# GpSimd's turn in an expert step: the low part of the rows ahead of the mixing's work

## What was changed

In each expert step, GpSimd's list now has `experts` (the low part, and every eighth step the gather) in front of the mixing's parts of that step. The start of `acc` moves from step 82 to step 81 of its batch's mixing, so that it still stands ahead of the first gather, which is at step 82. The other engines' lists are as they were.

```diff
-AT_GATES, AT_INIT = 77, 82
+AT_GATES, AT_INIT = 77, 81
...
             def phase(f, par, left, old):
                 for s in range(STEPS):
+                    experts(f, s, old)
                     for ahead_by, b, t, more in timeline(f, s, left):
                         mixer(b, t, more, (ahead_by % 2) ^ par)
-                    experts(f, s, old)
```

## The computation

```python
h = _L0_tok_ref(x, ...)                      # (8, 375, 256): layer norm, linear, relu
h = h + _L0_attn_ref(_layernorm(h), ...)
h = h + _L0_ffn_ref(_layernorm(h), ...)

# mixing, per batch, over the 375 rows; h has 32 states for each of 256 channels
def step(h, xt):
    d_t, b_t, c_t, u_t = xt
    h = h * jnp.exp(d_t[:, :, None] * A_T[None]) + b_t[:, None, :] * u_t[:, :, None]
    y = jnp.einsum('bdn,bn->bd', h, c_t)
    return (h, y)
out = (y + u * D_param) @ W_out.T

# experts: T = 375 rows a batch, 8 experts, hidden width 1024
weights = probs * (probs > 0.5)              # probs = sigmoid(x @ Wg + bg)
h = relu(einsum('td,edh->eth', x, W1) + b1)
expert_out = einsum('eth,ehd->etd', h, W2) + b2
combined = einsum('te,etd->td', weights, expert_out)
```

## Where the time went without the edit

| | |
|---|---|
| time, median of 3 runs | 1407.61 us (1407.28 to 1408.67) |
| the profiled execution's own time | 1409.29 us |
| its span | 1407.4 us |
| TensorE matmul busy | 1260.6 us, 90% |
| VectorE busy | 1109.6 us, 79% |
| ScalarE busy | 1096.8 us, 78% |
| GpSimd busy | 1076.2 us, 76% |

### One profiled run, no edit

How to read it: one execution, slowest core, us unless ns; L and a number is a source line. 1 busy time by engine, 2 the same in 40 slices (tenths; PEclk the granted TensorE clock), 3 DMA queues, 4 the chain that set the end, 5 groups by cost and what they waited for, 6 DMA issues and landing times. The chain is left out here.

```text
span 1407.4 us, 27487 instructions
## 1 busy us (share of the span) xinstructions
PE 1260.6 (90%) x8572; PEld 906.1 (64%) x8572; DVE 1109.6 (79%) x1975; ACT 1096.8 (78%) x2021; POOL 1076.2 (76%) x1054
## 2 busy tenths in 40 slices
PE   6456566989999999999899998999999999999997
PEld 4234334667767676767677776777676776777775
DVE  3787769999899989997999799998999799920000
ACT  2786856778878888788888887888888888966674
POOL 1365555978788878897899888887888789975554
PEclk8657677999999999999999999999999999999999
DMA  8475523433243424432443244342434244400000
GB/s 262 115 241 146 165 59 93 114 94 99 73 118 94 106 67 116 101 100 59 117 128 89 75 100 119 86 104 68 112 102 99 56 105 109 105 1 12 1 1 12
DMA packets 99000, 134.57 MB, mean 96 GB/s; under 512 B 9700, under 2 KB 96167, under 8 KB 98846
## 3 DMA queue, kind: packets, MB, share of 16 engines
q1 hardware_dynamic: 92286, 122.23, 33.8%
q10 hardware_dynamic: 6560, 10.49, 2.3%
HBM read 128.84 MB, written 3.84 MB: 94 GB/s over the span
## 5 line engine op out<-in xcount | busy, mean ns | idle before, releaser
L611 PE MATMUL O<-w_hi,fa 128*128 128x256 f16 x3072 | 576.7, 273 | 36.0 <-POOL fa L1359 35.2
L1359 POOL TENSOR_TENSOR fa<-fa 128x375 f16<-128x375 f32 x512 | 448.5, 889 | 119.9 <-ACT fa L830 118.6
L1161 DVE TENSOR_TENSOR_SCAN V<-decay,V 128x375 f32<-128x375 f32 x492 | 457.7, 930 | 32.5 <-ACT decay L809 32.0
L828 ACT ACTIVATE fa<-Z,hb_s,zs 128x375 f32<-128x375 f32 x512 | 344.3, 672 | 150.2 <-PE Z L597 149.3
L1347 POOL TENSOR_TENSOR y<-y,hs 128x750 f32<-128x750 f32 x224 | 369.7, 1650 | 86.9 <-DVE hs L1174 86.9
L611 PE MATMUL O<-w_lo,fa 128*128 128x256 f16 x1536 | 418.5, 272 | 0.0
L611 PEld LDWEIGHTS O<-w_hi,fa 128*128 128x128 f16 x3072 | 300.4, 98 | 112.3 <-POOL fa L1359 55.4
L830 ACT ACTIVATE fa<-Z,hb_s,zs 128x375 f16<-128x375 f32 x512 | 345.0, 674 | 2.4 <-PE O L611 2.4
L809 ACT ACTIVATE decay<-dl,chan_s 128x374 f32<-128x374 f32 x512 | 284.0, 614 | 6.8 <-DVE V L1161 6.0
L1150 DVE TENSOR_TENSOR V<-brow,V 128x375 f32<-128x375 f32 x512 | 268.8, 525 | 16.6 <-DMA brow<-bc_kept 16.6
L1174 DVE TENSOR_TENSOR hs<-crow,V 128x375 f32<-128x375 f32 x492 | 262.5, 534 | 2.0 <-DMA crow<-bc_kept 1.5
(11 more groups left out here) (172 smaller groups left out, 1034.6 us busy)
## 6 DMA issues: line engine op xcount, KB each, us to landing
brow<-bc_kept SPq DMA_DIRECT2D x256, 187.5 KB, 3.1
crow<-bc_kept SPq DMA_DIRECT2D x256, 187.5 KB, 3.1
x_tok<-in_x SPq DMA_DIRECT2D x42, 125.0 KB
xu<-in_x_t SPq DMA_DIRECT2D x21, 250.0 KB, 3.4
fa<-in_w ACTq DMA_DIRECT2D x4, 1024.0 KB, 5.7
w_hi<-in_w ACTq DMA_DIRECT2D x3, 1024.0 KB, 5.2
w_lo<-in_w ACTq DMA_DIRECT2D x3, 1024.0 KB, 5.6
out<-fa SPq DMA_DIRECT2D x8, 375.0 KB
```

The lines of the kernel that those rows point to most:

```text
L611: last = mm(O[:, b, cols], hp[hq][:, s % HR, t * P:t * P + 128], w2p[wp][:, e, j, :], start=(j == 0 and n == 0 and t != 1), stop=(j == HJ ...
L828: fn(h32[:, s % HR, :], Z[:, s % ZR, 0:T], ACT.Relu, **args)
L1161: v.tensor_tensor_scan(kept, decay[:, n % DR, h, :], drv[:, h, :], 0.0, ALU.mult, ALU.add).then_inc(S["scan_done"], 1)
L1359: g.tensor_tensor(hp[1][:, s % HR, 0:T], h32[:, s % HR, :], hp[0][:, s % HR, 0:T], ALU.subtract).then_inc(S["lo_done"], 1)
```

## Measured

Run time went up by 1.2%.

| | before | after |
|---|---|---|
| time, median of 4 runs | 1407.55 us (1407.28 to 1408.67) | 1425.57 us (1423.86 to 1427.24) |
| ratio to before | | 1.0124, 95% interval 1.0108 to 1.0140 |
| span of the profiled execution | 1407.4 us | 1425.4 us |
| TensorE matmul busy | 1260.6 us | 1272.5 us |

A forecast was written before the change was run, and what follows sets the result against it. TensorE was taken to bound the kernel between 240 and 1240 us, busy for 96%. Seven batches at 1.8 us give 12.6 us, less where VectorE alone sets the pace: 1395.5 us, range 1380 to 1409 us.

The forecast's parts named there:

- The low part's wait shrinks: TensorE's waits for GpSimd's low part, about 4.5 us a batch, were to fall by 1.8 us in each of seven batches.
- The additions may come later at no cost: In GpSimd's list, additions move behind a low part; VectorE may lag up to 2.3 us more before TensorE stops.
- its other side: GpSimd sits at a low part awaiting its relu, additions come later: about 1 us a batch lost, 1415 us; slower, 0.11.
- A shorter wait comes through as time: Over seven batches, 1.8 us less TensorE waiting each was counted as 12.6 us of kernel time gained.
- The clock: Between 240 and 1240 us TensorE was taken as busy for 96% at a granted clock of 1.00.

## Looking back

### Why the prediction was wrong

The prediction said 1395.5 us, and the kernel took 1425.57 us.

*The low part's wait shrinks.* Right, and by more than was counted: 12.6 us were expected over the kernel, and TensorE's waits for the low part fell from 35.2 to 17.0 us.

*The additions may come later at no cost.* This is the step that failed. The prediction weighed only how far VectorE may lag before TensorE waits for the low part; in its sum it took the additions that the shift pushes back as free and put no price on them. But the last addition of a batch has a reader of its own: the output projection, which TensorE does at a fixed step. In the trace of before that addition ended 0.4 us ahead of the projection, and the shift made it 2.5 us later, counted from the low part of step 44. TensorE waits there for about 1.7 us in each of seven batches, 12.2 us in all of the 18 us. This is the main cause of the slowdown, and it was shown from both sides: with the old order put back in the eight steps (of 64) that hold the last four additions the kernel took 1412.51 us, 1.0017 times the one before on the same chip, and that wait was gone; with the new order in these eight steps alone it took 1423.95 us, 1.0118 times the one before, with 12.0 us of the wait.

*Why it is 2.5 us later.* GpSimd has no free time between expert step 44 and the last addition, in step 49, so it can't make up what it loses: there the new order first lets it wait for a relu while an addition is ready, and later puts one more low part in front of the last addition. With step 44 alone back in the old order the projection's waits fell from 12.2 to 4.1 us, with step 49 alone to 6.5 us. The prediction had named this sort of loss as its other side (GpSimd at a low part whose relu isn't done, additions late, no catching up), at 1 us a batch and 1415 us; it was 1.7 us a batch at the projection alone, and the loss had further parts.

*A shorter wait comes through as time.* The prediction counted what TensorE waits less as what the kernel gains. This is wrong as well, and smaller. With the old order in those eight steps and the new one in all others, the low part's waits were 13.9 us shorter than before, yet the kernel was not faster (1.0017). In its trace TensorE instead waited 8.5 us for VectorE ahead of the transposes of the gates, 3.6 us more at the token layer beside the first batch's experts, and was busy for 6.7 us longer. Where VectorE came late to the gates, a small operation of its own on 125 x 24 numbers had been held beside GpSimd. In two of the changed kernel's five waits it was the addition of 1, which took 3.20 and 4.75 us where it had taken at most 0.82 us before, until GpSimd's unbroken run ended. In the other three it was the earlier addition of the bias, which took 1.39 instead of 0.22 us; this second part is read from the traces and was not tested. Moving the addition of 1 to ScalarE in the changed kernel lowered the gates' waits from 9.6 to 5.2 us; the time, 1420.74 us (ratio 1.0092), is not clear of the changed kernel's. In one batch the next operation was then held for 4.45 us. With the old order in the eight steps and this move together the kernel took 1409.05 us, 0.9989 times the one before (0.9967 to 1.0010): a tie.

*The clock.* The prediction took the granted clock of 1.00 for given. After the change TensorE's busy time for the same matmuls grew by 11.9 us, and the six stretches of 40 us at a granted clock of 0.96 account for 9.6 us. They lie at pauses of TensorE of 2.2 us and more: two at the gates, two at the low part, one at the token layer, and one that the kernel before has too. Whether a given pause costs it was not tested by itself: pauses of 2.43, 2.47 and 2.85 us in the trace of before were followed by a clock of 1.00, and so was one of 2.21 us in the changed kernel, so the length of a pause alone does not decide it. The Trainium skill, in "TensorE: Matmul & The Clock Gate", Part 1, says that the clock is gated by how busy the engine has been recently; the six stretches agree, and the pauses of before show that one of this length need not lead to it.

What stays open is whether the new order in the eight steps alone costs more than its waits at the projection: its medians and its ratio say 2 to 5 us more, but the interval of the ratio reaches down to the 12.0 us of waiting. Its longer busy time of TensorE (4.1 us) would fit; no run isolated it.

### What to carry to other kernels

Before work is moved back in an engine's list, look up every reader of its results, above all the last of a series: the slack is the gap in the trace between the end of the last item and the start of its first reader, and here it was 0.4 us where 2.5 us were spent. Where an order harms at a known place, as here at the end of a batch, the order can be chosen step by step; here that took the loss away and won nothing. On a kernel whose engines are all nearly full, a wait that is taken away in one place can come back at the next fixed meeting point: 13.9 us less waiting for the low part gave no shorter time, so the sum of a wait is not the gain.

### What the runs showed of the hardware

A small VectorE operation can be held behind a whole run of GpSimd instructions, not just one: adding 1 to 125 x 24 numbers took 3.20 us and ended within 0.03 us of the end of five back-to-back GpSimd instructions, and 4.75 us behind six in another batch; a reciprocal of the same size took 0.24 to 0.30 us in the same kernels. In other batches such an operation got through at the border between two GpSimd instructions: the addition of 1 with 0.69 us in the kernel before, and the addition of the bias with 1.39 us in the changed kernel, each ending within 0.04 us of such a border. The Trainium skill, in "SBUF — State Buffer", section "Who interferes with whom", says that VectorE and GpSimd share a port pair as an exclusive lock, that a `tensor_scalar` can take it and an operation with two inputs in SBUF contends for it with GpSimd's reads, and that the one that issues first has it for the whole instruction. The trace agrees in that VectorE stands still until a GpSimd instruction ends, and goes further: in the two long cases the operation got through at none of the borders inside GpSimd's run. What decides at a border is open.
